# Frequency products moved into the Gelu, events on several semaphores, other places for the bank jobs

### What does this kernel compute?

```python
y = silu(conv1x1(x, cv1_w))
a, bf = y[:, :C], y[:, C:]                      # C = 128
for i in range(3):
    bf = bf + attention(bf, qkv_w[i], proj_w[i], pe_w[i])
    bf = bf + fmffn(bf, fc1_w[i], fc1_b[i], cw[i], fc2_w[i], fc2_b[i])
return silu(conv1x1(concat([a, bf]), cv2_w))

def attention(x, qkv_w, proj_w, pe_w):          # 4 heads, key 16, value 32, n = 1024 positions
    q, k, v = split(conv1x1(x, qkv_w))
    attn = softmax(einsum('bhdn,bhdm->bhnm', q, k) * SCALE)
    out = einsum('bhdj,bhij->bhdi', v, attn) + dwconv3x3(v, pe_w)
    return conv1x1(out, proj_w)

def fmffn(x, fc1_w, fc1_b, cw, fc2_w, fc2_b):   # 340 hidden channels, windows of 4 x 4
    t = gelu(einsum(x, fc1_w) + fc1_b)
    f = rfft2(windows(t)) * complex(cw)
    return einsum(irfft2(f), fc2_w) + fc2_b
```

### Which lines change?

The second half of the frequency products (fc2, n = 1), eight pieces at places 26 to 35, becomes one piece at place 49, behind the Gelu of place 47 in ScalarE's order. The first half moves from places 11 to 16 to 26 to 31. The jobs qk, fc1, v, vt and one of inv get new places. The events of the scores, probabilities, maxima, sums and values are counted on 8, 4 or 2 semaphores in turn, by a new function `wait_event`, on all engines that wait for them. Waits for weights and for an earlier job are issued only for the first job of a kind.

```diff
     if not isinstance(value, int) or value > 0:
         eng.wait_ge(sem, value)
+
+
+def wait_event(eng, sems, per_step, j, n):
+
+    wait_from(eng, sems[n % len(sems)], per_step // len(sems) * j + (n // len(sems) + 1))
 
 
 def rect(d, size=SIDE):
@@ -699,15 +704,14 @@
 DONE_AT = 1
 SPLIT_AT, INVERT_AT = 19, 21
 
-QK_AT, QK_REST_AT = [59, 61], [60, 63]
+QK_AT, QK_REST_AT = [38, 41], [39, 43]
 PROJ_AT = [6, 8]
-ROWS_AT, INV_AT = [22, 54], [24, 55]
-V_AT, V_T_AT = [50, 52], [56, 57]
-FC1_AT = [18, 20, 38, 40, 42, 44]
+ROWS_AT, INV_AT = [22, 54], [24, 56]
+V_AT, V_T_AT = [51, 53], [57, 59]
+FC1_AT = [11, 13, 17, 19, 34, 36]
 GELU_AT = 47
 
-FC2_AT = [[11, 12, 13, 14, 15, 16],
-          [26, 27, 28, 30, 31, 32, 34, 35]]
+FC2_AT = [[26, 27, 28, 29, 30, 31], [49]]
 
 
...
@@ -805,18 +809,18 @@
     split_step = sem(st, "split_step")
     parts_out = sem(st, "parts_out")
     stack_in = sem(st, "stack_in")
-    max_full = sem(st, "max_full")
-    max_ready = sem(st, "max_ready")
-    sum_ready = sem(st, "sum_ready")
+    max_full = [sem(st, f"max_full{i}") for i in range(4)]
+    max_ready = [sem(st, f"max_ready{i}") for i in range(4)]
+    sum_ready = [sem(st, f"sum_ready{i}") for i in range(4)]
     max_split = sem(st, "max_split")
     inv_ready = sem(st, "inv_ready")
     rows_out = sem(st, "rows_out")
     rows_in = [sem(st, f"rows_in{h}") for h in range(2)]
     inv_out = sem(st, "inv_out")
     norm_in = [sem(st, f"norm_in{h}") for h in range(2)]
-    s_full = sem(st, "s_full")
-    prob_ready = sem(st, "prob_ready")
-    pv_done = sem(st, "pv_done")
+    s_full = [sem(st, f"s_full{i}") for i in range(8)]
+    prob_ready = [sem(st, f"prob_ready{i}") for i in range(8)]
+    pv_done = [sem(st, f"pv_done{i}") for i in range(2)]
...
 
-                                wait_from(act, pv_done, CHUNKS * j + (c - 1))
-                            act.wait_ge(s_full, 64 * j + (i + 1))
+                                wait_event(act, pv_done, CHUNKS, j, c - 2)
+                            wait_event(act, s_full, 64, j, i)
                             nc.scalar.activation(prob[c % 2][:, h, :], s_ps[i % 2][:],
-                                                 ACT.Exp).then_inc(prob_ready, 1)
+                                                 ACT.Exp).then_inc(prob_ready[i % 8], 1)
...
-                            act.wait_ge(max_ready, UNITS * half + (unit + 1))
+                            wait_event(act, max_ready, 2 * UNITS, j, UNITS * (hf + ahead) + unit)
                             nc.scalar.activation(max_ps[unit % 2][:], max_ps[unit % 2][:], ACT.Exp,
                                                  bias=neg_max[:, odd, unit:unit + 1],
-                                                 accum_out=row_sum[:, odd, unit:unit + 1]).then_inc(sum_ready, 1)
+                                                 accum_out=row_sum[:, odd, unit:unit + 1]).then_inc(
+                                                     sum_ready[unit % 4], 1)
                         if post and HEADS * c + h == GELU_AT:
                             gelu(j - 1)
...
-            def maximum(half, odd, unit):
-                dve.wait_ge(max_full, UNITS * half + (unit + 1))
+            def maximum(j, later, unit):
+                odd = later % 2
+                wait_event(dve, max_full, 2 * UNITS, j, UNITS * later + unit)
                 nc.vector.tensor_reduce(neg_max[:, odd, unit:unit + 1], max_ps[unit % 2][:], op=ALU.max,
-                                        axis=AX.X, negate=True).then_inc(max_ready, 1)
-
-            def split_maxima(half, odd):
-
-                dve.wait_ge(max_ready, UNITS * half + UNITS)
+                                        axis=AX.X, negate=True).then_inc(max_ready[unit % 4], 1)
+
+            def split_maxima(j, later):
+
+                half, odd = 2 * j + later, later % 2
+                wait_event(dve, max_ready, 2 * UNITS, j, UNITS * later + UNITS - 1)
                 nc.vector.tensor_copy(max_parts[:, 0, :], neg_max[:, odd]).then_inc(max_split, 1)
...
                 if kind == "qk":
 
 
-                    pe.wait_ge(qk_w_in, 16 * ((k + 1) // N_IMG) + 16)
+                    if n == 0:
+                        pe.wait_ge(qk_w_in, 16 * ((k + 1) // N_IMG) + 16)
                     last = nc.tensor.matmul(bank[:], w_qk[:], image_at(k + 1, at), start=True, stop=True)
                 elif kind == "v":
-                    pe.wait_ge(v_w_in, 16 * (k // N_IMG) + 16)
+                    if n == 0:
+                        pe.wait_ge(v_w_in, 16 * (k // N_IMG) + 16)
                     last = nc.tensor.matmul(bank[:], w_v[:], image_at(k, at), start=True, stop=True)
                 elif kind == "vt":
-                    pe.wait_ge(used["v"], 2 * k + 2)
+                    if n == 0:
+                        pe.wait_ge(used["v"], 2 * k + 2)
                     for m in range(4):
                         last = nc.tensor.transpose(bank[:, P * m:P * m + P],
                                                    v[:, P * (4 * n + m):P * (4 * n + m) + P], ident[:])
@@ -1402,15 +1414,15 @@
                     last = nc.tensor.transpose(bank[0:UNITS, 0:P], row_inv[:], ident[:])
                 elif kind == "proj":
                     i = j - 1
-                    pe.wait_ge(proj_w_in, 16 * (i // N_IMG) + 16)
-                    pe.wait_ge(norm_step, 4 * i + 4)
+                    if n == 0:
+                        pe.wait_ge(proj_w_in, 16 * (i // N_IMG) + 16)
+                        pe.wait_ge(norm_step, 4 * i + 4)
                     last = nc.tensor.matmul(bank[:], w_proj[:], att[:].rearrange("p a b -> p (a b)")[:, at],
                                             start=True, stop=True)
                 elif kind == "fc1":
                     t, i = n // 2, j - 1
-                    pe.wait_ge(fc1_w_in, 32 * (i // N_IMG) + 32)
                     if n == 0:
-
+                        pe.wait_ge(fc1_w_in, 32 * (i // N_IMG) + 32)
                         pe.wait_ge(used["proj"], 2 * i + 2)
                     last = nc.tensor.matmul(bank[0:ROWS[t]], w_fc1[:, P * t:P * t + ROWS[t]], image_at(i, at),
...
-                wait_from(pe, prob_ready, 64 * j + (i - 1))
+                wait_event(pe, prob_ready, 64, j, i - 2)
                 nc.tensor.matmul(s_ps[i % 2][:], k_st[u][0:KS, h, P * m:P * m + P],
                                  q_st[u][0:KS, h, HALF * hf:HALF * hf + HALF],
-                                 start=True, stop=True).then_inc(s_full, 1)
+                                 start=True, stop=True).then_inc(s_full[i % 8], 1)
...
                     wait_from(pe, norm_step, 4 * j + (2 * hf - 1))
-                pe.wait_ge(prob_ready, 64 * j + HEADS * (c + 1))
+                wait_event(pe, prob_ready, 64, j, HEADS * c + HEADS - 1)
                 for h in range(HEADS):
                     last = nc.tensor.matmul(pv_ps[HD * h:HD * h + HD], v_t[u][:, m, HD * h:HD * h + HD],
                                             prob[c % 2][:, h, :], start=(m == 0), stop=(m == NT - 1))
-                last.then_inc(pv_done, 1)
+                last.then_inc(pv_done[c % 2], 1)
...
             def maxima(j, u, hf, ahead, unit):
 
-                half, (later, odd) = 2 * j + hf + ahead, divmod(hf + ahead, 2)
+                later, odd = divmod(hf + ahead, 2)
                 if unit == 0 and odd == 0:
                     pe.wait_ge(stack_in, 16 * STACK_DMAS * (j + later + 1))
 
-                wait_from(pe, sum_ready, UNITS * half + (unit - 1))
+                wait_event(pe, sum_ready, 2 * UNITS, j, UNITS * (hf + ahead) + unit - 2)
                 h, m = divmod(unit, NT // 2)
                 first, at = HALF * odd + P * m, (u + later) % 2
                 for part in range(2):
                     keys = slice(HALF * part, HALF * part + HALF)
                     last = nc.tensor.matmul(max_ps[unit % 2][:, keys], q_st[at][0:KQ, h, first:first + P],
                                             k_st[at][0:KQ, h, keys], start=True, stop=True)
-                last.then_inc(max_full, 1)
+                last.then_inc(max_full[unit % 4], 1)
...
```

More of the change, by code:

```diff
@@ L885, in item @@
                 if not isinstance(k, int) or k > 1:
-                    sp.wait_ge(s_full, 64 * (k - 1))
+                    wait_event(sp, s_full, 64, k - 2, 63)
                 sp.wait_ge(parts_out, 16 * k + 16)
@@ L968, in _ @@
                 sp.wait_ge(norm_in[hf], 16 * HEADS * IMAGES)
-            sp.wait_ge(s_full, 64 * IMAGES)
-            sp.wait_ge(pv_done, CHUNKS * IMAGES)
+            wait_event(sp, s_full, 64, IMAGES - 1, 63)
+            wait_event(sp, pv_done, CHUNKS, IMAGES - 1, CHUNKS - 1)
             sp.dma_start(cv2, io["L1_conv_cv2_w"].rearrange("(t p) o -> p t o", p=P)).then_inc(cv2_in, 16)
@@ L1227, in finish @@
                 flat = att[:].rearrange("p a b -> p (a b)")
-                dve.wait_ge(pv_done, NT * (half + 1))
+                wait_event(dve, pv_done, CHUNKS, j, NT * hf + NT - 1)
```

(13 more changed lines are left out.)

### What does the profiler show before the change?

The page is one execution under the profiler, slowest core; times in us unless marked ns, Lnnn a source line. Parts: engine busy times, 40 slices in busy tenths (PEclk is TensorE's granted clock), DMA queues, the critical chain, the costliest instruction groups (busy, mean ns, idle before and its releaser), DMA issues.

```text
span 5103.2 us, 75972 instructions
## 1 busy us (share of the span) xinstructions
PE 4254.6 (83%) x19826; PEld 1711.7 (34%) x19826; DVE 3774.5 (74%) x4935; ACT 3769.8 (74%) x6654; POOL 2546.5 (50%) x4149
## 2 busy tenths in 40 slices
PE   4898688888888888888888888888888888888879
PEld 1333223333333333333333333333333333333334
DVE  7893487877778777777777777777787777777733
ACT  1221398888888888888888888888788888888843
POOL 6300005464655646456464554646556465564654
PEclk9897699999999999999999999999999999999979
DMA  5324223112121221222112121121311212121117
GB/s 201 140 115 187 68 37 70 27 33 39 25 45 26 39 34 27 45 52 43 29 27 44 26 45 27 34 39 25 72 26 33 39 25 44 27 41 31 26 54 280
DMA packets 129102, 286.62 MB, mean 56 GB/s; under 512 B 31088, under 2 KB 37744, under 8 KB 121712
## 3 DMA queue, kind: packets, MB, share of 16 engines
q1 hardware_dynamic: 128624, 280.95, 22.8%
HBM read 189.76 MB, written 91.10 MB: 55 GB/s over the span
## 4 chain that ended last, share of the span: by engine, by line
PE 45%; issue 16%; DVE 14%; ACT 12%; POOL 1%; DVEq 1%; ACTq 0%; DMA 0%; SPq 0%; POOLq 0%
PE pv_ps L1463 10%; PE max_ps L1478 8%; PE bank L1431 8%; PE s_ps L1449 7%; ACT max_ps L1171 5%; DVE neg_max L1238 5%; PE bank L1390 3%; PE bank L1415 2%; DVE att L1276 2%; ACT hid L1148 2%; ACT prob L1161 2%; PE bank L1407 1%; DVE hid L1318 1%; PE bank L1387 1%; DVE parts L1212 1%
## 5 line engine op out<-in xcount | busy, mean ns | idle before, releaser
L1238 DVE TENSOR_REDUCE neg_max<-max_ps 128x1 f32<-128x1024 f32 x1536 | 1864.1, 1216 | 823.1 <-PE max_ps L1478 782.1
L1161 ACT ACTIVATE prob<-s_ps 128x512 f32<-128x512 f32 x3072 | 1772.5, 602 | 625.6 <-PE s_ps L1449 620.7
L1171 ACT ACTIVATE max_ps<-max_ps,neg_max 128x1024 f32<-128x1024 f32 x1536 | 1680.7, 1094 | 101.6 <-DVE neg_max L1238 98.1
L1449 PE MATMUL s_ps<-q_st,k_st 99*128 99x512 bf16 x3072 | 1183.6, 402 | 308.6 <-ACT prob L1161 255.4
L1478 PE MATMUL max_ps<-k_st,q_st 96*128 96x512 bf16 x3072 | 993.9, 407 | 273.2 <-ACT max_ps L1171 241.5
L1073 POOL TENSOR_TENSOR z<-tmp 128x128 f32<-128x128 f32 x288 | 158.8, 579 | 1800.1 <-DVE tmp L1326 1796.3
L1463 PE MATMUL pv_ps<-prob,v_t 128*32 128x512 f32 x6144 | 863.0, 635 | 0.8 <-ACT prob L1161 0.8
L1449 PEld LDWEIGHTS s_ps<-q_st,k_st 99*128 99x128 bf16 x3072 | 314.8, 103 | 1327.8 <-ACT prob L1161 950.5
L1431 PEld LDWEIGHTS bank<-z,w_fc 128*128 128x128 f32 (+1 forms) x4608 | 615.5, 193 | 127.1 <-issue 52.7
L1431 PE MATMUL bank<-z,w_fc 128*128 128x128 f32 (+3 forms) x4608 | 623.2, 276 | 13.8 <-POOL z L1021 12.1
L1276 DVE SCALAR_TENSOR_TENSOR att<-v,w_pe,att 128x496 f32<-128x496 f32 (+3 forms) x768 | 597.6, 778 | 0.2
(11 more groups left out here) (125 smaller groups left out, 3962.7 us busy)
## 6 DMA issues: line engine op xcount, KB each, us to landing
parts_scratch<-parts SPq DMA_DIRECT2D x48, 768.0 KB, 3.9
q_st<-parts_scratch SPq DMA_DIRECT2D x288, 128.0 KB, 5.9
k_st<-parts_scratch SPq DMA_DIRECT2D x288, 128.0 KB, 6.5
xa<-in_x SPq DMA_DIRECT2D x32, 1024.0 KB, 7.6
norm<-inv_scratch SPq DMA_DIRECT2D x384, 64.0 KB, 2.0
x_scratch<-xa SPq DMA_DIRECT2D x16, 1024.0 KB, 4.1
x<-x_scratch SPq DMA_DIRECT2D x12, 1024.0 KB, 5.6
fc_freq_scratch<-fc_f SPq DMA_DIRECT2D x3, 3072.0 KB, 9.8
```

The source lines that it names most:

```text
L1161: nc.scalar.activation(prob[c % 2][:, h, :], s_ps[i % 2][:], ACT.Exp).then_inc(prob_ready, 1)
L1171: nc.scalar.activation(max_ps[unit % 2][:], max_ps[unit % 2][:], ACT.Exp, bias=neg_max[:, odd, unit:unit + 1], accum_out=row_sum[:, odd, u ...
L1238: nc.vector.tensor_reduce(neg_max[:, odd, unit:unit + 1], max_ps[unit % 2][:], op=ALU.max, axis=AX.X, negate=True).then_inc(max_ready, 1)
L1449: nc.tensor.matmul(s_ps[i % 2][:], k_st[u][0:KS, h, P * m:P * m + P], q_st[u][0:KS, h, HALF * hf:HALF * hf + HALF], start=True, stop=True) ...
```

### How fast was the old version?

| what | value |
|---|---|
| time, median of 3 | 5116.14 us (5113.44 to 5119.57) |
| profiled execution | 5105.02 us, span 5103.2 us |
| mean granted TensorE clock | 0.921 |
| busy: PE, DVE, ACT, POOL | 4254.6, 3774.5, 3769.8, 2546.5 us (83%, 74%, 74%, 50%) |
| chain that ended last | PE 45%; issue 16%; DVE 14%; ACT 12% |
| one step, 2500.2 to 2592.3 us | 92.1 us; busy PE 76.98, DVE 70.61, ACT 76.92, POOL 52.62 |
| waits: PEld s_ps <- ACT prob | 950.5 us, 1167 times |
| waits: DVE neg_max <- PE max_ps | 782.1 us, 644 times |
| waits: POOL z <- DVE tmp | 1796.3 us, 48 times, longest 41.0 |

### Faster or slower?

Run time went up by 2.5%.

The change made the kernel slower. It took 5242.48 us (median of 4 runs, 5241.42 to 5247.06) against 5114.79 us before (median of 4), a ratio of 1.025 with a 95% interval of 1.0233 to 1.0268. The forecast was 4,972 us.

A forecast was written before the change was run, and what follows sets the result against it. No single engine was taken to bind around the change; ScalarE, VectorE and TensorE waits alternate. Terms 1.2 + 0.8 + 2.2 - 1.7 + 0.5 = 3.0 us a step, times 48 images 144 us, gave 4,972 us, between 4,860 and 5,095.

The forecast's parts named there:

- the 144 us of the forecast: Whole kernel: 3.0 us gained a step, times 48 images, gives 144 us.
- The inverse transform starts later, but GpSimd is half idle; I expect no wait.: GpSimd's inverse transform: starts later, but first products moved back with it; no wait expected, no cost in the sum.
- The piece in the Gelu's hole: 1.2 us a step, and 0.8 us for the clock.: At the Gelu: 5.4 us of products fill TensorE's 5.07 us wait; 1.2 us a step, plus 0.8 us for clock.
- the sum: Gain per step: 1.2 + 0.8 + 2.2 - 1.7 + 0.5 = 3.0 us.
- The clock in the Gelu window rises.: Gelu window: clock was 0.85; no idle hole there should be worth 0.8 us a step.
- Moving the qk splits gives 2.2 us at the step's end and costs 1.7 us at places 38 to 43.: VectorE: step's end gains about 2.2 us; full slots 38 to 43 lose about 1.7 us, net of departing fc1 copies.
- the 7.40 us that the forecast started from: Step's end, where qk splits lie: 7.40 us against chunks of 4.90, hence about 2.2 us given back.
- its copies that leave: Slots 38 to 43, VectorE: qk splits cost about 1.7 us more than the fc1 copies leaving there.
- Fewer waits and counts save 0.5 us of issue time.: Issue time: fewer waits and fewer distinct counts save an estimated 0.5 us a step.
- The strongest way to a slower kernel: Splits on full VectorE delay maxima 5 us a step, GpSimd's later chain delays first products: some 5,190 us; slower 0.11.

### Why was the prediction wrong?

The kernel became slower, 5242 us against 5115 us, where 4,972 us were forecast. The main cause is that GpSimd's forward transform now runs beside VectorE up to the tightest stretch of VectorE's step, places 16 to 23, and slows it there, where the moves of qk and fc1 leave VectorE no slack. The second half of the frequency products is read out at place 49 instead of 35, so GpSimd's inverse and forward transform, 50 us in a row, now reach to place 25 of the next step (median of the steps; place 6 before).

That alone did not do it: with only the frequency products moved GpSimd reached place 24, and the kernel took 5066 us. With all moves made, VectorE has fc1 read-outs, convolution taps and the split of the maxima there and falls behind: four 128x16 operations that take 0.17 us alone took 0.39 to 0.62 us on average. In places 20 to 23 VectorE is busy 5.7 of 5.8 us and TensorE only 3.4 us. The granted TensorE clock falls to the lower of its two levels, 1.2 GHz, and the dense products of places 24 to 31 run into 6.6 us of low clock a step.

Leaving one tile of three out of the transform, so that GpSimd stops by place 18, took the kernel after from 5242 to 4995 us; the same cut in the kernel before took it from 5113 to 5059 us. So 193 us, more than the whole loss of 128 us, hang on this overlap. Without it the change would be a gain, but not the 144 us of the forecast: with the cut in both kernels it is 64 us.

The overlap as such is not new. Before, GpSimd ran beside the second half's convolution taps and the qk splits: a tap of 128x480 took 1.16 us there and 0.71 us in the kernel after, and all taps together took 598 us before and 583 us after. What is new is the stretch that it meets.

Point by point:

- **"The inverse transform starts later, but GpSimd is half idle; I expect no wait."** This is the step that failed. There were waits: VectorE waited 42.3 us in all, in every second step 1.1 us at the fc1 read-out of place 17, and TensorE 19.5 us. But VectorE's waits stayed, at 44.6 us, when the shorter transform gave 247 us back. The cost that was put at nothing is another: GpSimd costs by running beside VectorE's work. The shorter transform took 107 us off VectorE's busy time for the same operations. A rule of the Trainium skill bears on this, in "SBUF — State Buffer", section "Who interferes with whom": a VectorE operation with two inputs in SBUF, and a copy or cast in a two-port mode, contend with GpSimd for a shared port pair, and a reduction does not. The trace agrees for what stood in it: casts and two-input operations went from 0.17 to 0.70 us, while the row maxima, which read PSUM, took 1.22 us beside GpSimd and without it.
- **"The piece in the Gelu's hole: 1.2 us a step, and 0.8 us for the clock."** The mechanism was right: with only the frequency products moved, the four places that end with the Gelu took 10.9 us with the whole piece in them and 11.0 us before. That kernel took 5066 us, a gain of 44 us or 0.9 us a step. The steps themselves gained 1.4 us each, and 25 us were lost behind the last scores, where GpSimd's later chain stands alone; the sum had no term for that end. This is less than the 2.0 us of the sum, with the first cost of the GpSimd overlap already in it. With the shorter transform, moving the piece from place 49 to 45, ahead of the Gelu, cost 181 us, or 3.8 us a step.
- **"The clock in the Gelu window rises."** It did: in places 44 to 55 the low-clock time fell from 6.8 us a step to nothing where only the products moved, and to 3.4 us with all moves. Over the whole step it went from 11.9 to 8.0 us with the products alone, but to 13.3 us with all moves: VectorE starved TensorE in places 20 to 23, and the low clock then met places 24 to 31, where TensorE is full and each slow matmul counts.
- **"Moving the qk splits gives 2.2 us at the step's end and costs 1.7 us at places 38 to 43."** The gain was undersized and the cost more so. With qk, v, vt and inv put back alone the kernel took 5135 us, so their move costs 107 us, 2.2 us a step, instead of gaining 0.5 us. A step has 16 chunks of four places. The move gains 5.1 us in the last two and first two chunks, though the last chunk by itself was 6.0 us on average before and 5.1 us after, not the 7.40 us that the forecast started from. It loses 4.4 us in chunks 10 to 13: VectorE, busy 5.4 of 5.5 us in chunk 10, delays the maxima, TensorE works 4.2 us of it, and the piece in the Gelu runs partly at the low clock, 6.44 us instead of 5.4, so that the chunk of the Gelu takes 11.9 instead of 10.2 us. And it loses 3.2 us in chunks 4 to 7. For these the traces suggest a reason that was not tried by itself: the start of the step became shorter and GpSimd's 50 us did not, so that its transform ends at place 25 (median) instead of 22 with qk put back, though only 1 us later in time (32.1 us instead of 31.1 us into the step).
- **fc1.** The sum had only its copies that leave. Its earlier places cost 69 us, the difference between the kernel with the products moved (5066 us) and the one with the products and fc1 moved (5135 us). This pair differs by the semaphores too, so the 69 us are uncertain by what those do with the new places. Chunks 3 and 4 grew from 4.1 to 4.9 us each and chunk 9 from 4.4 to 6.1 us; chunks 10 and 11 fell by 1.2 and 0.7 us. TensorE's work in places 20 to 23 fell from 4.4 to 3.4 us, as the product of place 20 left. Why places 34 and 36 cost 1.7 us in chunk 9 was not followed.
- **"Fewer waits and counts save 0.5 us of issue time."** No row of the kernel before gave this 0.5 us. With the old places they saved nothing: the change of semaphores alone measured a ratio of 1.0005 (0.9996 to 1.0015), though 8,400 instructions fell away; the traces fit work done in the shadow of waits for ScalarE. With the new places the kernel with them took 5242 us and the kernel without them 5262 us, from four runs each of which the latter spread over 35 us, so a saving of 0.4 us a step is open there.
- **The strongest way to a slower kernel** named the splits on a full VectorE and GpSimd's later chain, at 5,190 us. The parties were the right ones, the way was not: TensorE waited for GpSimd three times in the whole run, 19.5 us together.

What stays open: how much of the 193 us is VectorE's delay itself and how much the clock behind it. No run held one of them fixed. Nor was it tried which of qk, v, vt and inv costs the 107 us.

### What carries over to other kernels?

When a job moves, follow what it releases on the other engines, and lay that engine's whole chain on the places of the next step: an engine that is half idle still costs if its busy half comes to lie beside the tightest stretch of VectorE. Weigh a stretch by what follows it, too: the overlap cost 1.5 us in the chunk where TensorE idled and 2.9 us in the next two, which were full of matmuls and ran in part at half the clock. And judge moves one by one: here the one that the change was built on gained 0.9 us a step, and two that came with it lost 1.4 and 2.2 us.

### What did the hardware show?

- VectorE operations on 16 elements a partition took 0.17 us without GpSimd and up to 0.70 us beside it, four times as long; a convolution tap of 128x480 went from 0.71 to 0.9 us on average, and to 1.16 us in the kernel before, where GpSimd ran beside the other half's taps; a reduction of 1,024 elements took 1.22 us either way, and copies out of PSUM 0.69 us either way.
- The 48 matmuls of one piece took 6.44 us where the product ahead of them ran at the low clock (mean clock 0.86 in that chunk), and 5.62 us at place 45, at a mean clock of 0.95 in that stretch.
- Some 7,300 register operations fewer, on TensorE from 4566 to 1222 and on ScalarE from 4860 to 856, changed the time of the kernel with the old places by nothing that could be measured.
